# Attention on one Trainium2 core: the low halves of the probabilities, computed on two engines or on one

## The chip, the cores and the metric

The kernel runs on one core of a Trainium2 chip. The metric is the device time of one execution in microseconds (us), as the median of several runs. Besides these runs, one execution was recorded by the hardware profiler; all rows below come from it.

## What is computed

Two transformer-like blocks follow each other on 2048 tokens of width 128. Each block normalises its input, computes an attention and a gate from a mixture of experts, and adds their product to the input. Only the first block's attention is touched. Cut to what matters:

```python
H, HD, D = (16, 64, 128)             # x: (1, 2048, 128)
Q = (x @ Wq.T + bq).reshape(B, N, H, HD)
K = (x @ Wk.T + bk).reshape(B, N, H, HD)
V = (x @ Wv.T + bv).reshape(B, N, H, HD)
scores = jnp.einsum('bnhd,bmhd->bhnm', Q, K)
scores = scores * (SCALE * adaptive_scale)[None, :, None, None] / TEMP
w = jax.nn.softmax(scores, axis=-1)
attn = jnp.einsum('bhnm,bmhd->bnhd', w, V).reshape(B, N, H * HD)
y = x + (attn @ Wo.T + bo)
```

## The kernel before, in words

The scores of a head are a 2048 x 2048 matrix, held with the keys on the partitions. The kernel cuts it into units of 128 keys x 512 queries: 4 query blocks (`NB`) x 16 key tiles (`NT`) are 64 units (`STEPS`) of a head, and 16 heads (`H`) make 1024 (`UNITS`). Unit u is step k = u % 64 of head u // 64.

Each unit passes through three engines:

- TensorE computes the scores in two matmuls into one of two PSUM banks (lines 859 and 860).
- ScalarE takes the exponential into the f32 buffer `prob` (line 945).
- A probability is used as two 16-bit numbers. Its high part is read in place, as the upper 16 bits of the f32 word (`prob_high`, bf16). The low part, `prob - prob_high` rounded to f16, is computed by a helper (line 721) into `prob_low`. This subtraction is the split that the change is about: one instruction of 128 x 512 elements for a unit.
- TensorE multiplies both parts with the values, 12 matmuls (lines 808, 810 and 811), and accumulates the head's output.

There are `PBUF = 5` buffers of `prob` and `prob_low`. TensorE's order is written out by hand: at each step it issues the scores of unit u and then the product of unit u - `LAG`, with `LAG = 3`. Semaphores carry the rest: a split waits for its exponential (`exp_done`) and for the product that used its buffer five units ago (`pv_done`), and a product waits for its split.

Who splits is set by `ON_VECTOR = (3, 8, 13)`: units with u % 16 equal to 3, 8 or 13 are split by VectorE, 12 in a head, and the other 52 by GpSimd. VectorE counts its splits on `low_vector`, GpSimd on `low_pool`, and `lower_count` tells the product's wait which count to look for. GpSimd does nothing else in this stage once the 32 splits of the values are done.

VectorE works in the order of its program. In head h it also prepares head h + 1. At each step it has, in this order: the q_stack split of a projection (steps 1 to 4, line 1019, two operands in SBUF), the yT addition of the output projection (line 1001), the row maxima of two score banks (line 1030, 32 in a head, at steps 8 to 60), the copy and scaling of weights (step 62), the split of unit u - 1 if it is VectorE's, and at steps 3, 19, 35 and 51 the normalised contexts of a finished query block (lines 990 and 994). Whatever stands ahead of a split delays it, and a split that waits for its exponential holds up all behind it.

Some work comes in pairs of heads, by the table `TURN`. A "T" transposes contexts on TensorE (line 826), a "W" multiplies them with `Wo` (line 832), and VectorE adds the result to yT. Both use the score banks, so the scores two uses later wait for ScalarE's copy or for yT. An even head from 2 on has one T at step 6 and one W at step 8; an odd head from 1 to 13 has T at 21, 39 and 55 and W at 36, 52 and 60. In head 15 there is no next head to prepare, and so no maxima and no projections.

Of the kernel before, what the change touches and what calls it, by code (L numbers as in the profile page):

```python
# [18 lines left out]
ALU = mybir.AluOpType  # L19
# [6 lines left out]
NT = N // P  # L26
# [49 lines left out]
def base(eng, sem, value):  # L76


    key = (id(value.i), sem.name, value.times)
    if key not in BASES:  # L80
        register = eng.alloc_register(f"{sem.name}_base")
        eng.reg_mul(register, value.i, value.times)
        BASES[key] = eng.snap(register, donate=True)
    return BASES[key]


def ge(eng, sem, value):

    if isinstance(value, Count):
        value = value.value() if isinstance(value.i, int) else base(eng, sem, value) + value.plus  # L90
    if not (isinstance(value, int) and value <= 0):
        eng.wait_ge(sem, value)
# [178 lines left out]
def blk(t, b):  # L271
    return t[:, b * BLK:(b + 1) * BLK]
# [309 lines left out]
UNITS = H * STEPS  # L582
LAG = 3
PBUF = 5
# [4 lines left out]
V_BANKS = (2, 3)  # L589
PAIRS = NT * NB // 2  # L590

ON_VECTOR = (3, 8, 13)


PROJ_AT = {0: 0, 1: 1, 2: 2, 3: 3}
# [10 lines left out]
def max_pairs(k):  # L606

    done = lambda j: (max(0, min(j, MAX_TO) - MAX_FROM) * PAIRS + MAX_TO - MAX_FROM - 1) // (MAX_TO - MAX_FROM)
    return range(done(k), done(k + 1))
# [8 lines left out]

VALUE_UNITS = NT * 2
VALUES_AT = {NB + u * (STEPS - NB) // VALUE_UNITS: u for u in range(VALUE_UNITS)}  # L620


def lower_on_vector(u):
    return u % NT in ON_VECTOR


def lower_count(u, on_vector):

    return sum(lower_on_vector(e) == on_vector for e in range(u + 1))


def jobs_of(h):
# [24 lines left out]
def attention_of_first_block(nc, K):  # L657
# [4 lines left out]
    with ExitStack() as ctx:  # L662
        sb = lambda n, w, dt=F32, p=P: ctx.enter_context(nc.sbuf_tensor(n, [p, w], dt))
        sem = lambda n: ctx.enter_context(nc.semaphore(n))
# [12 lines left out]
        prob, prob_low = sb("prob", PBUF * BLK), sb("prob_low", PBUF * BLK, F16)  # L677
# [3 lines left out]
        prob_high = prob[:, :].bitcast(BF16).rearrange("p (n two) -> p n two", two=2)[:, :, 1]  # L681
# [18 lines left out]
        job_ready, job_done = sem("job_ready"), sem("job_done")  # L700
        split = sem("kq_split")
        max_mm, max_taken, top_ready = sem("max_mm"), sem("max_taken"), sem("top_ready")
        scored, exp_done, low_pool, low_vector, pv_done = (
            sem(n) for n in ("scored", "exp_done", "low_pool", "low_vector", "pv_done"))
        o_rz_ready, ctx_ready = sem("o_rz_ready"), sem("ctx_ready")
        block = ctx.enter_context(nc.Block())
        QM = 32
# [3 lines left out]
        def score_bank_free(eng, use):  # L711

            if USE_OF[use] >= len(S_BANKS):
                kind, n = SCORE_USES[USE_OF[use] - len(S_BANKS)]
                eng.wait_ge(exp_done if kind == "unit" else job_done, n + 1)

        def lower(eng, u, done):

            ge(eng, exp_done, u + 1)
            ge(eng, pv_done, u + 1 - PBUF)  # L720
            eng.tensor_tensor(blk(prob_low, u % PBUF), blk(prob, u % PBUF), blk(prob_high, u % PBUF),  # L721
                              ALU.subtract).then_inc(done, 1)

        def value(u, first):

            t, half = divmod(u, 2)
            return values[:, t, half * 8:half * 8 + 8, first:first + HD]

        def by_head(a):
            return a.rearrange("p (h d) -> p h d", d=HD)  # L730
# [60 lines left out]
        def _(pe):  # L791
            def pv(u):
                h, k = divmod(u, STEPS)
                nb, mt = divmod(k, NT)
                on_vector = lower_on_vector(u)
                pe.wait_ge(low_vector if on_vector else low_pool, lower_count(u, on_vector))
                if mt == 0:

                    ge(pe, ctx_ready, h * NB + nb - 1)
                if u == 0:  # L800
                    pe.wait_ge(v_low, VALUE_UNITS)
                    pe.wait_ge(constants_set, V_ONES_SET)
                at = u % PBUF * BLK
                buf = lambda t, j: t[:, at + j * P:at + (j + 1) * P]
                v = values[:, mt, h, :]
                for j in range(TPB):
                    o = O[:, nb % 2, j, :]
                    pe.matmul(o, buf(prob_high, j), v[:, 0:OW], start=(mt == 0 and j == 0), stop=False,  # L808
                              skip_group_check=True)
                    pe.matmul(o[:, 0:HD], buf(prob_high, j), v[:, OW:VW], start=False, stop=False, skip_group_check=True)  # L810
                    mm = pe.matmul(o, buf(prob_low, j), v[:, 0:OW], start=False, stop=(mt == NT - 1),  # L811
                                   skip_group_check=True)
                mm.then_inc(pv_done, 1)
# [77 lines left out]
            for h in range(-1, H):  # L891
                main, prep = h >= 0, h < H - 1
                for k in range(STEPS):
# [11 lines left out]
                    u = h * STEPS + k - LAG  # L905
                    if u >= 0:
                        pv(u)
            for u in range(UNITS - LAG, UNITS):
                pv(u)
# [53 lines left out]
        @block.gpsimd  # L963
        def _(pool):
            pool.memset(all_ones[:, :].bitcast(F32), 1.0).then_inc(constants_set, 1)
            pool.memset(v_bias[:, :].bitcast(F32), 0.0).then_inc(constants_set, 1)

            pool.wait_ge(constants_set, V_BIAS_SET)
            pool.memset(zeros[:, :], 0.0).then_inc(constants_set, 1)
            pool.wait_ge(constants_set, ZEROS_SET)  # L970
            for s in range(2):
                pool.memset(k_low[s][HD:HD + 1, :], 1.0).then_inc(constants_set, 1)

            pool.wait_ge(constants_set, K_ONES_SET)
            pool.memset(values[:, :, :, HD], 1.0).then_inc(constants_set, 1)
            for u in range(VALUE_UNITS):
                pool.wait_ge(v_high, u + 1)
                pool.tensor_tensor(value(u, HD + 1), by_head(blk(v32, u % PBUF)), value(u, 0),
                                   ALU.subtract).then_inc(v_low, 1)
            for u in range(UNITS):  # L980
                if not lower_on_vector(u):
                    lower(pool, u, low_pool)

        @block.vector
        def _(dve):
# [10 lines left out]
            def job(h, k):  # L996
                kind, n = jobs_of(h)[k]
                j = JOB[h, k]
                if kind == "W":
                    dve.wait_ge(job_ready, j + 1)  # L1000
                    dve.tensor_tensor(blk(yT, n), blk(yT, n), job_bank(j), ALU.add).then_inc(job_done, 1)
# [13 lines left out]
            def projection(g, n):  # L1015

                s = g % 2
                dve.wait_ge(proj_done, g * NB + n + 1)
                dve.tensor_tensor(blk(q_stack[s], n), kq32[n % 2][:, :], blk(k_stack[s], n), ALU.subtract).then_inc(split, 1)  # L1019

            def tops(g, n):
                dve.wait_ge(max_taken, g * PAIRS + (n + 1) * PAIRS // 2)
                half = maxima[:, n * NT * NB // 2:(n + 1) * NT * NB // 2].rearrange("p (t b) -> p t b", b=NB)
                dve.tensor_reduce(top[:, n * 8:(n + 1) * 8], half, AX_X, ALU.max).then_inc(top_ready, 1)

            def maximum(g, p):
                nt, mb = max_pair(p)
                at = M_BANK + 2 * (p % 2)
                dve.wait_ge(max_mm, g * PAIRS + p + 1)
                dve.reduce_max(maxima[:, nt * NB + mb:nt * NB + mb + 2], ps[:, at:at + 2, :], AX_X).then_inc(max_taken, 1)  # L1030
# [7 lines left out]
            for h in range(-1, H):  # L1038
                main, prep = h >= 0, h < H - 1
                for k in range(STEPS):  # L1040
                    u = h * STEPS + k
                    if prep and k - 1 in PROJ_AT:
                        projection(h + 1, PROJ_AT[k - 1])
                    if (h, k - 1) in JOB:
                        job(h, k - 1)
                    if prep:
                        for p in max_pairs(k):
                            maximum(h + 1, p)
                        if k in TOPS_AT:
                            tops(h + 1, TOPS_AT[k])  # L1050
                        if not main and k == STEPS - 1:
                            dve.tensor_scalar(yT[:, :], xnT[:, :], K.col(C_BO), None, ALU.add).then_inc(y_started, 1)
                            dve.wait_ge(y_started, 1)
                    if h + 2 < H and k == STEPS - 2:
                        weights(h + 2)
                    if u >= 1 and main and lower_on_vector(u - 1):
                        lower(dve, u - 1, low_vector)
                    if main and k % NT == LAG and u >= NT:
                        contexts(*divmod(u // NT - 1, NB))
            if lower_on_vector(UNITS - 1):  # L1060
                lower(dve, UNITS - 1, low_vector)
            contexts(H - 1, NB - 1)
            for k in TURN[0]:
                job(H, k)
# [503 lines left out]
```

## Time and profile before

| What | Value |
| --- | --- |
| Median of 3 runs | 1876.28 us (1875.26 to 1878.9) |
| Profiled execution | 1880.79 us |
| Span in the trace | 1878.9 us |
| Busy share of the span | TensorE 90%, VectorE 70%, ScalarE 58%, GpSimd 64% |
| First attention, heads 0 to 15 | 368.48 us to 1588.41 us of the span |

A row of a timeline has a start and a duration in us, the engine, the line in the kernel, the operation and its tiles; what stands in brackets is the engine's idle time before it and who ended that. Rows that follow each other with one form are merged (x3). PE is TensorE, DVE VectorE, ACT ScalarE, POOL GpSimd. Matmuls are pipelined: the record of one can reach into that of the next. The granted clock (PEclk) is a share of TensorE's full speed.

### The profile page before, as it was taken

To read this page: it belongs to the slowest core of one execution; us is meant where nothing else is said; L and a number is where in the kernel's file an instruction comes from. 1 tells how busy PE (TensorE), PEld (TensorE's weight loads), DVE (VectorE), ACT (ScalarE), POOL (GpSimd) and SP (SyncE) were. 2 spreads that over 40 slices of the span, in tenths; PEclk is the share of its full clock that TensorE was granted. 3 is DMA by queue.
4 is the path that set the end of the run, shared out by engine and by line. 5 is a ranking of instruction groups with operands and counts; after the bars stand their busy time and mean duration, and the time that the engine had idled before them with its cause. 6 is when DMAs were issued, how large, how long until landed. Compare 5 with 4: busy or idle time off the path is not lost. (4 is left out here: it accounts for less than half of the span.)

```text
span 1878.9 us, 44305 instructions
## 1 busy us (share of the span) xinstructions
PE 1684.3 (90%) x17733; PEld 996.8 (53%) x17733; DVE 1318.7 (70%) x1800; ACT 1085.4 (58%) x1888; POOL 1207.4 (64%) x1063
## 2 busy tenths in 40 slices
PE   4798894999999999999999999999999998498998
PEld 2576661345555555555555555555555555255886
DVE  5598886776767768667676676776867753653777
ACT  2487774755556555655556655555565566275554
POOL 2255553677767767767776776866776787023996
PEclk8699997999999999999999999999999999689999
DMA  1111101011010010100101101011010100002221
GB/s 58 58 57 67 45 23 44 4 28 31 2 33 13 21 33 2 32 15 20 31 2 32 26 7 33 2 31 28 7 31 2 31 2 20 17 1 79 77 84 54
DMA packets 42074, 55.68 MB, mean 30 GB/s; under 512 B 10106, under 2 KB 34818, under 8 KB 39683
## 3 DMA queue, kind: packets, MB, share of 16 engines
q1 hardware_dynamic: 41876, 52.93, 10.1%
q8 instruction: 137, 2.24, 0.5%
q14 instruction: 61, 0.50, 0.1%
HBM read 30.61 MB, written 1.19 MB: 17 GB/s over the span
## 5 line engine op out<-in xcount | busy, mean ns | idle before, releaser
L721 POOL TENSOR_TENSOR prob_low<-prob 128x512 f16<-128x512 f32 x832 | 889.5, 1091 | 327.6 <-ACT prob L945 323.6
L945 ACT ACTIVATE prob<-ps 128x512 f32<-128x512 f32 x1024 | 611.9, 600 | 507.2 <-PE ps L860 506.9
L1030 DVE TENSOR_REDUCE maxima<-ps 128x2 f32<-128x1024 f32 x512 | 625.3, 1223 | 238.6 <-PE ps L888 233.6
L808 PE MATMUL ps<-values,prob 128*128 128x65 f16 x4096 | 492.0, 195 | 22.1 <-DVE prob_low L721 20.2
L808 PEld LDWEIGHTS ps<-values,prob 128*128 128x128 bf16 x4096 | 382.0, 98 | 214.6 <-issue 60.3
L810 PE MATMUL ps<-values,prob 128*128 128x64 f16 x4096 | 487.7, 196 | 0.0
L811 PE MATMUL ps<-values,prob_low 128*128 128x65 f16 x4096 | 484.4, 193 | 0.0
L859 PE MATMUL ps<-q_stack,k_stack 128*128 128x512 f16 x1024 | 392.3, 383 | 39.5 <-ACT prob L945 19.3
L810 PEld LDWEIGHTS ps<-values,prob 128*128 128x128 bf16 x4096 | 387.5, 98 | 59.7 <-issue 5.0
L860 PE MATMUL ps<-q_row,k_low 65*128 65x512 f16 x1024 | 394.6, 385 | 0.0
L811 PEld LDWEIGHTS ps<-values,prob_low 128*128 128x128 f16 x4096 | 387.4, 100 | 0.0
L887 PE MATMUL ps<-k_stack,q_row 64*128 64x512 f16 x512 | 199.2, 391 | 0.2 <-DMA k_stack<-k_stack 0.2
L888 PE MATMUL ps<-k_stack,q_upper 64*128 64x512 f16 x512 | 199.2, 391 | 0.0
L721 DVE TENSOR_TENSOR prob_low<-prob 128x512 f16<-128x512 f32 x192 | 175.0, 912 | 27.0 <-ACT prob L945 26.9
L489 POOL TENSOR_TENSOR f_hidden<-f_hidden,f_weight 128x512 f32<-128x512 f32 x64 | 98.0, 1536 | 117.7 <-ACT f_hidden L471 117.7
L887 PEld LDWEIGHTS ps<-k_stack,q_row 64*128 64x128 f16 x512 | 47.3, 93 | 223.9 <-issue 127.8
L1483 POOL TENSOR_TENSOR f_product<-f_product,f_weight 128x512 f32<-128x512 f32 x72 | 121.3, 1709 | 53.0 <-DMA f_weight<-combine 41.2
L532 DVE TENSOR_TENSOR f_hidden_lo<-f_hidden,f_hidden_hi 128x512 fp32r<-128x512 f32 x128 | 130.3, 1057 | 0.0
L859 PEld LDWEIGHTS ps<-q_stack,k_stack 128*128 128x128 f16 x1024 | 99.4, 97 | 49.3 <-ACT prob L945 21.6
L1019 DVE TENSOR_TENSOR q_stack<-kq,k_stack 128x512 f16<-128x512 f32 x64 | 44.3, 692 | 100.6 <-ACT k_stack L935 100.6
L471 ACT ACTIVATE f_hidden<-ps,f_b 128x512 f32<-128x512 f32 x128 | 87.9, 688 | 42.2 <-PE ps L402 33.1
L860 PEld LDWEIGHTS ps<-q_row,k_low 65*128 65x128 f16 x1024 | 99.8, 98 | 0.1
(241 smaller groups left out, 2294.5 us busy)
## 6 DMA issues: line engine op xcount, KB each, us to landing
f_weight<-combine SPq DMA_DIRECT2D x17, 1024.0 KB, 4.7
f_w_raw<-in_f_w SPq DMA_DIRECT2D x16, 256.0 KB, 2.7
q_row<-k_stack SPq DMA_DIRECT2D x64, 64.0 KB, 2.0
q_upper<-k_stack SPq DMA_DIRECT2D x64, 64.0 KB, 2.0
k_stack<-k_stack SPq DMA_DIRECT2D x64, 64.0 KB, 2.0
k_low<-q_stack SPq DMA_DIRECT2D x16, 256.0 KB, 3.1
q_stack<-q_row SPq DMA_DIRECT2D x16, 256.0 KB, 3.0
f_w_raw<-in_f_w SPq DMA_DIRECT2D x27, 128.0 KB, 2.1
```

What stands on the lines that cost most here:

```text
L532: dve.tensor_tensor(blk(h_lo, k), blk(hr, k), blk(h_hi, k).bitcast(F32), ALU.subtract).then_inc(h_low, 1)
L721: eng.tensor_tensor(blk(prob_low, u % PBUF), blk(prob, u % PBUF), blk(prob_high, u % PBUF), ALU.subtract).then_inc(done, 1)
L808: pe.matmul(o, buf(prob_high, j), v[:, 0:OW], start=(mt == 0 and j == 0), stop=False, skip_group_check=True)
L810: pe.matmul(o[:, 0:HD], buf(prob_high, j), v[:, OW:VW], start=False, stop=False, skip_group_check=True)
L811: mm = pe.matmul(o, buf(prob_low, j), v[:, 0:OW], start=False, stop=(mt == NT - 1), skip_group_check=True)
L859: pe.matmul(unit_bank(u), k_stack[s][:, m], blk(q_stack[s], nb), start=True, stop=False)
L860: pe.matmul(unit_bank(u), k_low[s][0:HD + 1, m], blk(q_row[s], nb)[0:HD + 1, :], start=False, stop=True).then_inc(scored, 1)
L887: pe.matmul(bank(at), q_row[s][0:HD, q], blk(k_stack[s], mb)[0:HD, :], start=True, stop=True)
L888: pe.matmul(bank(at + 1), q_upper[s][HD:P, q], blk(k_stack[s], mb + 1)[HD:P, :], start=True, stop=True).then_inc(max_mm, 1)
L945: act.activation(blk(prob, u % PBUF), unit_bank(u), ACT.Exp).then_inc(exp_done, 1)
L1030: dve.reduce_max(maxima[:, nt * NB + mb:nt * NB + mb + 2], ps[:, at:at + 2, :], AX_X).then_inc(max_taken, 1)
L1483: pool.tensor_tensor(blk(hu, k), blk(hu, k), blk(cb[s], b), ALU.mult).then_inc(h_ready, 1)
```

## The change

`ON_VECTOR`, its two helpers and the second semaphore go. GpSimd splits all 1024 units in their order, VectorE none, and each product waits for one count, `low_done`.

```diff
-ON_VECTOR = (3, 8, 13)
...
-def lower_on_vector(u):
-    return u % NT in ON_VECTOR
-
-
-def lower_count(u, on_vector):
-
-    return sum(lower_on_vector(e) == on_vector for e in range(u + 1))
...
-        def lower(eng, u, done):
-
-            ge(eng, exp_done, u + 1)
-            ge(eng, pv_done, u + 1 - PBUF)
-            eng.tensor_tensor(blk(prob_low, u % PBUF), blk(prob, u % PBUF), blk(prob_high, u % PBUF),
-                              ALU.subtract).then_inc(done, 1)
...
-                on_vector = lower_on_vector(u)
-                pe.wait_ge(low_vector if on_vector else low_pool, lower_count(u, on_vector))
+                pe.wait_ge(low_done, u + 1)
...
             for u in range(UNITS):
-                if not lower_on_vector(u):
-                    lower(pool, u, low_pool)
+                pool.wait_ge(exp_done, u + 1)
+                ge(pool, pv_done, u + 1 - PBUF)
+                pool.tensor_tensor(blk(prob_low, u % PBUF), blk(prob, u % PBUF), blk(prob_high, u % PBUF),
+                                   ALU.subtract).then_inc(low_done, 1)
...
-                    if u >= 1 and main and lower_on_vector(u - 1):
-                        lower(dve, u - 1, low_vector)
                     if main and k % NT == LAG and u >= NT:
                         contexts(*divmod(u // NT - 1, NB))
-            if lower_on_vector(UNITS - 1):
-                lower(dve, UNITS - 1, low_vector)
```

VectorE's order in an odd head around the split of unit 35, from step 35 to step 41 (`contexts` are the normalised outputs, `maxima` is the reduction of two score banks, `yT` the addition of a W, `top` the maximum over a row's parts). Before:

```order
L990 RECIPROCAL o_rz<-ps 128x4
L994 TENSOR_TENSOR contexts<-ps,o_rz 128x4x64
L1030 TENSOR_REDUCE maxima<-ps 128x2
L721 TENSOR_TENSOR prob_low<-prob 128x512
L1001 TENSOR_TENSOR yT<-yT,ps 128x512
L1030 TENSOR_REDUCE maxima<-ps 128x2 x3
L1024 TENSOR_REDUCE top<-maxima 128x8
```

With the change:

```order
L973 RECIPROCAL o_rz<-ps 128x4
L977 TENSOR_TENSOR contexts<-ps,o_rz 128x4x64
L1013 TENSOR_REDUCE maxima<-ps 128x2
L984 TENSOR_TENSOR yT<-yT,ps 128x512
L1013 TENSOR_REDUCE maxima<-ps 128x2 x3
L1007 TENSOR_REDUCE top<-maxima 128x8
```

The split that stood between a maximum and yT is gone; the order of the rest is the same.

VectorE's order in the same head around the split of unit 51, from step 50 on. Before:

```order
L1030 TENSOR_REDUCE maxima<-ps 128x2 x3
L990 RECIPROCAL o_rz<-ps 128x4
L994 TENSOR_TENSOR contexts<-ps,o_rz 128x4x64
L721 TENSOR_TENSOR prob_low<-prob 128x512
L1001 TENSOR_TENSOR yT<-yT,ps 128x512
L1030 TENSOR_REDUCE maxima<-ps 128x2 x3
```

With the change (x6 are the maxima of steps 43 to 51, which a split of unit 45 divided before):

```order
L1013 TENSOR_REDUCE maxima<-ps 128x2 x6
L973 RECIPROCAL o_rz<-ps 128x4
L977 TENSOR_TENSOR contexts<-ps,o_rz 128x4x64
L984 TENSOR_TENSOR yT<-yT,ps 128x512
L1013 TENSOR_REDUCE maxima<-ps 128x2 x5
```

The split between contexts and yT is gone, and yT follows contexts.

GpSimd's whole part in the first attention is the same row before and after, apart from its count (`values<-prob,values` are the splits of the values, ahead of head 0). Before:

```order
L978 TENSOR_TENSOR values<-prob,values 128x8x64 x32
L721 TENSOR_TENSOR prob_low<-prob 128x512 x832
L662 UNCONDITIONAL_BRANCH
```

With the change:

```order
L959 TENSOR_TENSOR values<-prob,values 128x8x64 x32
L964 TENSOR_TENSOR prob_low<-prob 128x512 x1024
L652 UNCONDITIONAL_BRANCH
```

The 192 splits join GpSimd's one queue, each in its place among the others; TensorE's instructions and their order do not change.

## Rows read from the trace of the kernel before

**Rows 1.** The page: busy time of each engine, its share of the span, instructions.
```profile
PE 1684.3 (90%) x17733; PEld 996.8 (53%) x17733; DVE 1318.7 (70%) x1800; ACT 1085.4 (58%) x1888; POOL 1207.4 (64%) x1063
```

**Rows 2.** Busy time by stretch, heads 0, 1, 7, 10, 11 and 15.
```profile
core 0: us, PE busy (x) PEld busy (x) DVE busy (x) ACT busy (x) POOL busy (x), PEclk, DMA share, GB/s
368.48:445.25 76.77, 71.47 (x938) 37.79 (x939) 55.16 (x62) 44.66 (x76) 56.79 (x52) 0.96 0.09 20
445.25:526.65 81.40, 76.45 (x992) 41.68 (x993) 56.19 (x65) 45.05 (x78) 55.17 (x53) 0.96 0.08 19
...
909.35:990.74 81.39, 76.42 (x993) 41.59 (x994) 56.20 (x65) 45.04 (x78) 55.17 (x53) 0.96 0.08 19
...
1144.96:1218.96 74.00, 71.02 (x980) 38.51 (x981) 54.96 (x63) 43.96 (x76) 55.85 (x53) 1.00 0.09 22
1218.96:1299.23 80.27, 75.31 (x993) 41.10 (x994) 56.30 (x65) 45.05 (x78) 55.38 (x53) 0.98 0.08 19
...
1527.55:1588.41 60.86, 58.98 (x950) 38.15 (x950) 16.10 (x23) 39.79 (x67) 56.87 (x54) 1.00 0.01 3
```

**Rows 3.** Waits of heads 0 to 14 (368.48 to 1527.5): us, times, longest.
```profile
POOL prob_low L721 <- ACT prob L945: 320.4, 321, 2.6
...
PE ps L808 <- DVE prob_low L721: 20.2, 39, 1.1
...
PE ps L859 <- DVE yT L1001: 18.1, 28, 1.2
```

**Rows 4.** Timeline of head 11, steps 5 and 6, TensorE.
```profile
1226.11 0.38 PE L860 MATMUL ps<-q_row,k_low 65*128 65x512 f16 x1
1226.33 0.19 PE L808 MATMUL ps<-values,prob 128*128 128x65 f16 x1
...
1227.71 0.39 PE L859 MATMUL ps<-q_stack,k_stack 128*128 128x512 f16 x1 [0.85 <-ACT prob L945]
1227.93 0.38 PE L860 MATMUL ps<-q_row,k_low 65*128 65x512 f16 x1
1229.39 0.21 PE L808 MATMUL ps<-values,prob 128*128 128x65 f16 x1 [1.08 <-DVE prob_low L721]
```

**Rows 5.** Timeline of the same steps: ScalarE, VectorE, GpSimd.
```profile
1225.19 0.64 ACT L945 ACTIVATE prob<-ps 128x512 f32<-128x512 f32 x1
...
1227.20 0.69 DVE L1019 TENSOR_TENSOR q_stack<-kq,k_stack 128x512 f16<-128x512 f32 x1 [0.58 <-ACT k_stack L935]
1227.81 1.53 DVE L721 TENSOR_TENSOR prob_low<-prob 128x512 f16<-128x512 f32 x1
...
1227.73 3.50 POOL L721 TENSOR_TENSOR prob_low<-prob 128x512 f16<-128x512 f32 x3 [2.59 <-ACT prob L945]
```

**Rows 6.** Head 15: three GpSimd splits, two exponentials; the page's groups of splits.
```profile
1562.37 3.04 POOL L721 TENSOR_TENSOR prob_low<-prob 128x512 f16<-128x512 f32 x3 [0.33 <-ACT prob L945]
...
1528.18 0.60 ACT L945 ACTIVATE prob<-ps 128x512 f32<-128x512 f32 x1 [0.63 <-PE ps L860]
1528.99 0.60 ACT L945 ACTIVATE prob<-ps 128x512 f32<-128x512 f32 x1 [0.21 <-PE ps L860]
...
L721 POOL TENSOR_TENSOR prob_low<-prob 128x512 f16<-128x512 f32 x832 | 889.5, 1091 | 327.6 <-ACT prob L945 323.6
...
L721 DVE TENSOR_TENSOR prob_low<-prob 128x512 f16<-128x512 f32 x192 | 175.0, 912 | 27.0 <-ACT prob L945 26.9
```

**Rows 7.** Timeline of head 11, steps 36 to 38 and 52 to 54, VectorE and TensorE.
```profile
1265.84 0.68 DVE L721 TENSOR_TENSOR prob_low<-prob 128x512 f16<-128x512 f32 x1
1266.43 0.68 DVE L1001 TENSOR_TENSOR yT<-yT,ps 128x512 f32<-128x512 f32 x1
...
1267.17 0.39 PE L859 MATMUL ps<-q_stack,k_stack 128*128 128x512 f16 x1 [1.24 <-DVE yT L1001]
...
1284.41 1.47 DVE L721 TENSOR_TENSOR prob_low<-prob 128x512 f16<-128x512 f32 x1
1285.81 0.67 DVE L1001 TENSOR_TENSOR yT<-yT,ps 128x512 f32<-128x512 f32 x1
...
1286.54 0.39 PE L859 MATMUL ps<-q_stack,k_stack 128*128 128x512 f16 x1 [0.49 <-DVE yT L1001]
```

More of the change, by code:

```diff
@@ L702, in attention_of_first_block @@
         max_mm, max_taken, top_ready = sem("max_mm"), sem("max_taken"), sem("top_ready")
-        scored, exp_done, low_pool, low_vector, pv_done = (
-            sem(n) for n in ("scored", "exp_done", "low_pool", "low_vector", "pv_done"))
+        scored, exp_done, low_done, pv_done = (sem(n) for n in ("scored", "exp_done", "low_done", "pv_done"))
         o_rz_ready, ctx_ready = sem("o_rz_ready"), sem("ctx_ready")
```

## The prediction

> **What bounds the kernel now.** I read the page first for the engine sums: over the whole span TensorE is busy 90%, VectorE 70%, GpSimd 64% [rows 1]. That is an average over stages, and only one stage holds the edited code, so next I cut the first attention into its 16 heads, from the first score product of a head to that of the next [rows 2]. Head 0 starts at 368.48 us and head 15 ends at 1588.41 us: 1219.9 us of the span. An even head takes 74.0 us at a granted clock of 1.00, an odd one 80.3 us at 0.98 or 81.4 us at 0.96, and head 15, in which there is no next head to prepare, 60.9 us. In an even head TensorE is busy 71.0 of 74.0 us, VectorE 55, GpSimd 56. So TensorE sets the pace in heads 0 to 14, and the other two have about 18 us to spare in each. In head 15 it is closer: GpSimd 56.9 of 60.9 us.
>
> Then the waits of heads 0 to 14 [rows 3]: TensorE stood idle for a split (prob_low) of VectorE 39 times, 20.2 us in all, and 28 times for VectorE's yT, 18.1 us. It waited on the PE row for no split of GpSimd in these heads. GpSimd itself waited 321 times for the exponential, 320.4 us.
>
> The timeline says why VectorE's splits are late though it has time [rows 4, 5]. In head 11 the exponential of unit 3 ends at 1225.83. VectorE is in order, and the q_stack split of the fourth projection, which starts at 1227.20, stands ahead. The split of unit 3 starts at 1227.81 and takes 1.53 us, since GpSimd runs a split beside it; the product of unit 3 starts at 1229.39. GpSimd had been idle for 2.59 us before 1227.73, as unit 3 was not its own.
>
> **The change, part by part.** The orders show that TensorE's, ScalarE's and SP's work stays; 192 splits leave VectorE, and GpSimd has 1024 in place of 832. PBUF and LAG stay, so no buffer is freed later than its product.
>
> (a) TensorE's waits for VectorE's splits, heads 0 to 14. The matmul records overlap: a score matmul of 0.38 us is followed by the product after 0.22 us (1226.11 to 1226.33), so an idle time in a row is 0.16 us less than the delay. In head 11: 1229.39 - 1227.93 - 0.22 = 1.24 us, where the row says 1.08 idle [rows 4]. All 39: between 20.2 and 20.2 + 39 x 0.16 = 26.4 us [rows 3]. I take **26**, since the rows looked at have such a tail. 7 of the 39 are at unit 3 of the odd heads, 32 at units 3, 19, 35 and 51 of the eight even ones; that leaves (26 - 7 x 1.24) / 32 = 0.54 us for each of these.
>
> Would GpSimd have been ready? Alone, it starts a split each 1.00 us: three take 3.04 us and one 1.04, (3.04 - 1.04) / 2 [rows 6]. For unit 3 of head 11 it is idle when the exponential ends at 1225.83 and would be done by 1226.95; the product would start at 1227.93 + 0.22 = 1228.15. The tightest place is the next unit: its split starts at 1227.73 and, alone, ends at 1228.77; A unit of scores and product without maxima lasts 0.80 us on TensorE (in head 15 two exponentials start at 1528.18 and 1528.99 [rows 6]), so TensorE would ask for it at 1228.95. 0.18 us is left. Over a head, 64 splits x 1.00 = 64 us lie beside 72 us or more of TensorE. The 12 splits x 15 heads added, 180 us, are less than the 320 us that GpSimd stood waiting for exponentials [rows 3].
>
> (b) What VectorE does sooner. In odd heads the split of unit 35 stands ahead of the yT addition that frees a score bank: they start at 1265.84 and 1266.43, and TensorE's next scores start at 1267.17, after an idle 1.24 us [rows 7]. Without the split yT starts at 1265.84, 0.59 us sooner. The split of unit 51 takes 1.47 us from 1284.41 and yT follows at 1285.81; TensorE idles 0.49, with the tail 0.65 us, and without the split yT would be done before TensorE asks. 7 odd heads x (0.59 + 0.65) = **8.7 us**. The third yT of an odd head follows a maximum, not a split: its wait stays.
>
> (c) The clock. All seven odd heads (1 to 13) show a fall of the granted clock to its lower level (1.2 of 2.4 GHz) right behind the wait at unit 3: 0.98 in five of them (head 11 stands for these), 0.96 in heads 1 and 7. The even heads 2 to 14, where a context transpose fills part of that wait, stay at 1.00 [rows 2]. With the 1.24 us gone an odd head has less idle there than an even one has now, so I expect the falls to go. Price from above: (1 - 0.96) x 81.4 x 2 + (1 - 0.98) x 80.3 x 5 = 6.5 + 8.0 = 14.5 us. From below: head 7 is 1.12 us longer than head 11 for 0.02 more, and nine such steps (two each in heads 1 and 7, one in five heads) are 10.1 us. I take **12.3**, the middle.
>
> (d) Head 15. With no maxima TensorE needs about 0.80 us for a unit, GpSimd 1.00, so GpSimd sets the pace. The first exponential ends at 1528.18 + 0.60 [rows 6], 1.23 us into the head. Then 0.08 to the first split, 63 starts of 1.00, 1.04 for the last, 0.5 for the last product: 65.85 us against 60.86 [rows 2]: **+5.0**. Less is excluded by the 1.00; with the mean of all splits of before, 1.091 us [rows 6], it would be 63 x 1.091 + 2.85 = 71.6, +10.7. I take 5.0: most contended splits of before ran beside a split of VectorE, and these are gone.
>
> Everything behind head 15 is untouched. VectorE's 175 us of removed busy time are worth nothing beyond (a) to (c).
>
> Sum: -26 - 8.7 - 12.3 + 5.0 = **-42.0 us**. The profiled execution took 1880.8 us (span 1878.9), 4.5 us above the median of the runs shown, 1876.28; it would come to 1838.8, and the median to **1834**.
>
> A rule speaks against the change. A GpSimd split takes 1.04 us (the last of the three above) against 0.68 us on VectorE with nothing beside it [rows 6, 7]; 192 x 0.36 = 69 us more engine time. The Trainium skill, GPSIMD Engine Reference (Engine selection), says elementwise work belongs on VectorE, as GpSimd is about twice as slow for two inputs; the trace has 1.5 times. Were all of that added time waited for, the kernel would end near 1876 + 69 = 1945 us, an estimate; how that could come about is rival 3. By the rows it is hidden, except in head 15.
>
> **The rivals.**
> 1. The falls of the clock stay. For: the wait for an exponential just ahead, 0.85 us before the scores at 1227.71 [rows 4], remains. Against: it stands in the even heads too, beside part of the wait that goes, and they stay at 1.00. Without (c): 1834 + 12.3 = 1846.
> 2. The wait at unit 3 comes back one unit on. For: the 0.18 us of split 4; anything late by that (a slower split, a later exponential, a transfer that the maxima of step 8 need) refills it. Price: of the 26 us, unit 3 has 7 x 1.24 in odd heads and 8 x 0.54 in even ones, 13.0; with the falls staying, 1834 + 13.0 + 12.3 = 1859.
> 3. Slower: GpSimd becomes the bound in all heads. Place: its in-order queue beside what VectorE still does with two SBUF operands (four q_stack splits, a yT). It decides from 74.0 / 64 = 1.16 us per split on. With 1.25, between 1.00 and the 1.5 that a split beside VectorE's took (3.50 less two steps of 1.00) [rows 5], a head takes 80: eight even heads +6.0, odd ones 0, head 15 +19: about +67, 1943 us. Against: while VectorE reduces maxima out of PSUM the splits take 1.04.
> 4. The gains and head 15 cancel: within the noise.
>
> **How the numbers follow.** A run of this kernel can tell 0.2% (3.8 us) from no change. Forecast 0.63, rival 1 0.17, rival 2 0.10, rival 3 0.07, rival 4 0.03. Faster is the first three, 0.90; same 0.03; slower 0.07. Range: at the good end (a) 26.4, (c) 14.5 and head 0's own fall of (1 - 0.96) x 76.8 = 3.1, about 1828, less 2 for the median's own spread: 1826. At the other end the falls stay, (a) is 20.2 and (d) 10.7: 1876.3 - 20.2 - 8.7 + 10.7 = 1858. Rivals 2 to 4 are left outside, 0.20.
>
> **What would show it.** Right: no wait of TensorE for a split in heads 0 to 14, even heads near 72 us, odd ones near 76.5 at clock 1.00, head 15 at 65 to 66 us with GpSimd busy all through; a split's mean near 1.04 us. (c) wrong: odd heads still at 0.98. (d) wrong: head 15 beyond 67. The whole wrong: TensorE's waits for GpSimd's splits spread over heads 0 to 14.

## The result, and the profile after

The changed kernel takes 1833.53 us in the median of 4 runs (1832.23 to 1835.7), the kernel before 1875.78 us (1875.26 to 1878.9, 4 runs, one more than in the table ahead): a ratio of 0.9773, 95% interval 0.9756 to 0.9789. That is 42.3 us less; the forecast was 1834 us, 42.0 us less.

The page of the changed kernel has these two rows in place of those of [rows 1] and [rows 6]:

```profile
PE 1666.1 (91%) x17733; PEld 991.6 (54%) x17733; DVE 1175.1 (64%) x1608; ACT 1086.9 (59%) x1888; POOL 1363.1 (74%) x1255
...
L964 POOL TENSOR_TENSOR prob_low<-prob 128x512 f16<-128x512 f32 x1024 | 1044.4, 1042 | 124.3 <-ACT prob L926 123.0
```

GpSimd has 192 instructions more, and its mean split fell from 1.091 to 1.042 us: no split runs beside one of VectorE any longer. The heads show where the time went. Busy time by stretch, heads 0, 1, 7, 10, 11 and 15, columns as in [rows 2]:

```profile
368.24:439.45 71.21, 67.94 (x938) 36.79 (x939) 46.69 (x50) 44.72 (x76) 65.97 (x64) 1.00 0.09 21
439.45:515.51 76.06, 73.27 (x992) 40.55 (x993) 47.68 (x54) 45.11 (x78) 65.52 (x65) 1.00 0.09 20
...
882.85:958.82 75.97, 73.18 (x992) 40.41 (x993) 47.65 (x54) 45.08 (x77) 65.47 (x65) 1.00 0.09 20
...
1106.54:1178.24 71.70, 70.23 (x981) 38.74 (x981) 46.50 (x51) 44.00 (x76) 65.25 (x65) 1.00 0.10 22
1178.24:1254.26 76.02, 73.24 (x992) 40.52 (x993) 47.67 (x54) 45.09 (x77) 65.51 (x65) 1.00 0.09 20
...
1473.89:1539.73 65.84, 63.76 (x950) 36.38 (x950) 4.49 (x11) 39.82 (x68) 65.25 (x66) 1.00 0.01 2
```

An even head went from 74.0 to 71.7 us, an odd one from 80.3 or 81.4 to 76.0, head 0 from 76.8 to 71.2, and the clock is 1.00 in all of them. Head 15 went the other way, from 60.9 to 65.8 us, with GpSimd busy for 65.25 of them.

The place of [rows 4, 5], steps 6 to 8 of head 11, TensorE and GpSimd:

```profile
1187.21 0.38 PE L841 MATMUL ps<-q_row,k_low 65*128 65x512 f16 x1
1187.43 0.19 PE L789 MATMUL ps<-values,prob 128*128 128x65 f16 x1
...
1188.24 0.20 PE L789 MATMUL ps<-values,prob 128*128 128x65 f16 x1
...
1185.18 1.06 POOL L964 TENSOR_TENSOR prob_low<-prob 128x512 f16<-128x512 f32 x1 [0.77 <-ACT prob L926]
1187.01 3.06 POOL L964 TENSOR_TENSOR prob_low<-prob 128x512 f16<-128x512 f32 x3 [0.77 <-ACT prob L926]
```

The split of unit 3 runs from 1185.18 to 1186.24, and its product follows the scores after the usual 0.22 us, at 1187.43: the 1.24 us are gone. The first of the three splits from 1187.01 on, that of unit 4, takes 1.06 us by itself and ends at 1188.07; product 4 starts at 1188.24, 0.17 us later. The waits from 367 to 1484 us (heads 0 to 14 and the first 10 us of head 15), as in [rows 3]:

```profile
POOL prob_low L964 <- ACT prob L926: 123.0, 278, 1.1
...
PE ps L840 <- DVE yT L984: 10.4, 21, 0.6
```

TensorE's matmuls have no wait for a split left there; its weight loads, which overlap the matmuls, still wait 66 times for one, 16.3 us in all, where they waited 91 us before. Of the 28 waits for yT 21 remain. GpSimd's waiting fell from 320 to 123 us, 197 us less for 180 splits.

### The profile page after: what moved, and what is told of

Same layout as the page of the kernel before. It is cut to its first block and busy times, and to the rows that moved or that the text cites. A ratio compares the mean times of both kernels' runs of the same rounds, so it can differ in the third digit from the quotient of the medians.

```text
span 1831.8 us, 44305 instructions
## 1 busy us (share of the span) xinstructions
PE 1666.1 (91%) x17733; PEld 991.6 (54%) x17733; DVE 1175.1 (64%) x1608; ACT 1086.9 (59%) x1888; POOL 1363.1 (74%) x1255
## 5 line engine op out<-in xcount | busy, mean ns | idle before, releaser
L964 POOL TENSOR_TENSOR prob_low<-prob 128x512 f16<-128x512 f32 x1024 | 1044.4, 1042 | 124.3 <-ACT prob L926 123.0
L789 PE MATMUL ps<-values,prob 128*128 128x65 f16 x4096 | 487.0, 194 | 2.1 <-POOL prob_low L964 1.3
L791 PE MATMUL ps<-values,prob 128*128 128x64 f16 x4096 | 482.7, 195 | 0.0
L792 PE MATMUL ps<-values,prob_low 128*128 128x65 f16 x4096 | 479.4, 192 | 0.0
L840 PE MATMUL ps<-q_stack,k_stack 128*128 128x512 f16 x1024 | 387.7, 379 | 31.9 <-ACT prob L926 20.6
L841 PE MATMUL ps<-q_row,k_low 65*128 65x512 f16 x1024 | 389.9, 381 | 0.0
L462 ACT ACTIVATE f_hidden_hi<-f_hidden 128x512 fp32r<-128x512 f32 x128 | 79.8, 625 | 10.0 <-POOL f_hidden L489 10.0
```

What stands on the lines that cost most here:

```text
L840: pe.matmul(unit_bank(u), k_stack[s][:, m], blk(q_stack[s], nb), start=True, stop=False)
L841: pe.matmul(unit_bank(u), k_low[s][0:HD + 1, m], blk(q_row[s], nb)[0:HD + 1, :], start=False, stop=True).then_inc(scored, 1)
L964: pool.tensor_tensor(blk(prob_low, u % PBUF), blk(prob, u % PBUF), blk(prob_high, u % PBUF), ALU.subtract).then_inc(low_done, 1)
```

## The experiments

**One: head 15 shared again.** VectorE's list of the kernel before, in head 15 alone:

```diff
-    return u % NT in ON_VECTOR
+    return u // STEPS == H - 1 and u % NT in ON_VECTOR
```

> VectorE splits units 3, 8 and 13 of each 16 in head 15 alone; heads 0 to 14 leave every split to GpSimd. Theory (GpSimd sets the pace of head 15 only, at 1.00 us for a split): head 15 goes back from 65.8 to 60.9 us, heads 0 to 14 keep their 71.7 and 76.0 us, and the time falls by 5.0 us from 1833.5 to 1828.5. Rival (head 15's end is hidden by the work behind it, or VectorE's splits cost as much as they relieve): 1833 to 1834.

Measured: 1828.56 us (1828.2 to 1833.61, 5 runs), 0.9747 of before (0.9725 to 0.9769). Heads 0 and 15 by stretch:

```profile
369.56:442.33 72.77, 69.51 (x939) 37.47 (x940) 46.72 (x50) 44.67 (x76) 66.37 (x64) 0.98 0.09 21
...
1477.11:1537.97 60.86, 58.98 (x950) 38.17 (x950) 16.08 (x23) 39.78 (x68) 57.02 (x54) 1.00 0.01 2
```

Head 15 is back at 60.86 us, and the median falls by the same 5.0 us: nothing behind it hides that term. The intervals of this ratio and of the first one overlap, so it is the stretch of head 15 that shows it. Head 0 shows a fall of the clock (0.98) with no split on VectorE, so head 0 can fall without it.

**Two: unit 3 alone on VectorE.**

```diff
-    return u % NT in ON_VECTOR
+    return u // STEPS < H - 1 and u % STEPS == 3
```

> VectorE splits unit 3 of heads 0 to 14 alone. Theory (the wait at unit 3 is 1.24 us in odd heads and 0.71 in even ones, and it is what lets the clock fall): even heads 72.4 us at clock 1.00, odd heads 71.7 + 4.3 + 1.2 plus 1.1 to 1.6 for each fall, so 78.4 to 80 at 0.96 to 0.98; head 0 at 0.96 again; time 1833.5 + 5.7 + 8.7 + about 13 = 1861 (1855 to 1865). Rival (the falls came from the other waits of VectorE): odd heads 77.3 us at clock 1.00, time 1848.

Measured: 1863.22 us (1859.06 to 1864.92, 4 runs), 0.9918 of before (0.9892 to 0.9944). Heads 1, 3, 10 and 11 by stretch:

```profile
446.60:523.91 77.31, 73.44 (x992) 40.48 (x993) 49.12 (x55) 45.06 (x78) 65.15 (x64) 1.00 0.09 20
...
596.32:676.41 80.09, 76.23 (x993) 41.72 (x994) 49.12 (x55) 45.06 (x78) 65.28 (x64) 0.96 0.08 19
...
1131.39:1203.80 72.41, 70.41 (x980) 38.68 (x981) 47.97 (x52) 43.96 (x75) 64.62 (x64) 1.00 0.10 22
1203.80:1282.49 78.69, 74.84 (x993) 41.15 (x993) 49.13 (x55) 45.05 (x78) 65.28 (x64) 0.98 0.09 20
```

The even head grew by 0.71 us. Heads 1 and 13, which happen to have no fall here, show the wait by itself; in head 1 it is 77.31 - 76.06 = 1.25 us. The other five of the seven odd heads have falls, and head 0 has too (0.93); head 11 with 0.98 is 78.69 - 77.31 = 1.4 us longer, head 3 with 0.96 2.8 us. So this wait lets the clock fall, though not every time, and a step of 0.02 costs 1.4 us.

**Three: units 19, 35 and 51 alone on VectorE.**

```diff
-    return u % NT in ON_VECTOR
+    return u // STEPS < H - 1 and u % STEPS in (19, 35, 51)
```

> VectorE splits units 19, 35 and 51 of heads 0 to 14 alone. Theory: even heads get back 0.48 + 0.40 + 0.48 = 1.4 us (73.1), odd heads the 0.59 + 0.65 = 1.2 us of the two yT additions that stand behind a split (77.3), the clock stays at 1.00; time 1833.5 + 8 x 1.36 + 7 x 1.24 = 1853. Rival (the falls of the clock came from these waits): odd heads at 0.98, time 1863 or more. Rival (the yT waits of odd heads come from the maxima alone): odd heads stay at 76.0, time 1844.

Measured: 1854.45 us (1853.45 to 1856.08, 4 runs), 0.988 of before (0.9856 to 0.9904). Heads 10 and 11:

```profile
1119.66:1192.77 73.11, 70.66 (x980) 38.59 (x981) 49.63 (x54) 43.99 (x76) 63.51 (x62) 1.00 0.10 22
1192.77:1270.06 77.29, 73.41 (x992) 40.57 (x993) 50.82 (x57) 45.09 (x78) 63.10 (x62) 1.00 0.09 20
```

+1.4 us in the even head, +1.3 in the odd one, clock 1.00: both rivals are out. These waits cost their own length and no clock.

**Four: yT ahead of the maximum.** The changed kernel, with VectorE's addition one step earlier:

```diff
-                    if (h, k - 1) in JOB:
-                        job(h, k - 1)
+                    if (h, k) in JOB:
+                        job(h, k)
                     if prep:
                         for p in max_pairs(k):
```

> As the changed kernel, but VectorE adds yT in the step of its product, ahead of that step's maximum, in place of one step later. Theory (the waits that are left at yT, 0.80 us twice in an odd head and 0.37 us once in an even one, come from the maximum that stands ahead): odd heads 76.0 - 1.6 = 74.4, even heads 71.3, time 1833.5 - 7 x 1.6 - 7 x 0.37 = 1820. Rival (TensorE then waits as long for the maximum that comes later): 1833.

Measured: 1821.81 us (1820.76 to 1822.99, 4 runs), 0.9707 of before (0.9684 to 0.973). Heads 11 and 10 by stretch:

```profile
1170.53:1244.93 74.40, 72.90 (x992) 40.41 (x993) 48.13 (x53) 45.09 (x78) 65.26 (x65) 1.00 0.09 21
1098.99:1170.53 71.54, 70.20 (x980) 38.60 (x981) 47.95 (x53) 44.00 (x76) 65.48 (x65) 1.00 0.10 22
```

The timeline of step 36 of head 11, TensorE and VectorE, where [rows 7] begin in the kernel before:

```profile
1211.97 1.02 PE L813 MATMUL ps<-contextsT,a_wo 128*128 128x512 f32 x2
...
1213.03 0.69 DVE L984 TENSOR_TENSOR yT<-yT,ps 128x512 f32<-128x512 f32 x1
1213.64 1.22 DVE L1013 TENSOR_REDUCE maxima<-ps 128x2 f32<-128x1024 f32 x1
```

yT starts about when its product ends (1211.97 + 1.02), and the maximum comes after it. The two waits for yT that an odd head of the changed kernel still had came from that order: the odd head lost 1.6 us. The even head lost only 0.16 us where 0.37 were expected.

**Five and six: how much slower may GpSimd be?** A memset behind each split, 64 columns, then 192. The lines for 64 columns:

```diff
...
+                ge(pool, spare_set, u - 3)
+                pool.memset(spare[:, u % 4 * 64:u % 4 * 64 + 64], 0.0).then_inc(spare_set, 1)
```

> As the changed kernel, with a memset of 64 columns (into a spare tile that nothing reads) behind each of GpSimd's 1024 splits. It makes GpSimd's step s longer than 1.00 us; s is read from the trace. Theory (TensorE paces heads 0 to 14, GpSimd head 15, and a head of GpSimd's lasts 64 x s): even heads stay at 71.7 us as long as s is below 71.7 / 64 = 1.12, odd heads at 76.0 below 1.19; head 15 grows to 64 x s + 1.8. With s near 1.10 only head 15 moves, by 6 us, and the time is 1840. Rival (GpSimd is on the edge in every head, for it only has 0.18 us at the tightest unit): every head grows by 64 x (s - 1.00), the time by about 100 us.

> The same with a memset of 192 columns. Theory: with s near 1.3 all heads are at GpSimd's pace of 64 x s = 83 us, the time is 1833.5 + 8 x 11.5 + 7 x 7.2 + 18 = 1994 and TensorE waits for splits in every head; with another s the heads are at 64 x s all the same. Rival (there is slack left beyond that): even heads stay below 64 x s.

Measured, one execution each: 1882.1 us with s = 1.083, 1994.8 us with s = 1.196. Heads 10, 11 and 15 of the first, and heads 10 and 15 of the second:

```profile
1136.12:1208.08 71.96, 70.53 (x980) 38.58 (x981) 46.78 (x48) 43.95 (x75) 68.39 (x127) 1.00 0.10 22
1208.08:1289.72 81.64, 75.87 (x993) 41.17 (x993) 51.44 (x57) 45.37 (x78) 71.37 (x131) 0.96 0.08 19
1515.30:1587.72 72.42, 65.68 (x950) 35.38 (x950) 4.49 (x11) 39.79 (x67) 71.91 (x134) 1.00 0.01 2
```

```profile
1201.62:1284.40 82.78, 76.25 (x981) 38.30 (x981) 50.72 (x52) 44.43 (x75) 75.49 (x127) 0.96 0.08 20
...
1618.97:1699.13 80.16, 66.72 (x950) 35.55 (x950) 4.49 (x11) 39.76 (x68) 79.76 (x134) 1.00 0.01 2
```

s is the median distance of two splits' starts. With s = 1.083 an even head and head 15 are near what was expected (72.0 for 71.7, and 72.4 for 64 x 1.083 + 1.8 = 71.1), but the odd heads are 5.6 us longer, and the kernel is as slow as the one before. The 1994.8 us agree with the expected 1994 by cancelling: head 10 is 6 us above 64 x 1.196 = 76.5. Neither theory nor rival had this. The timeline at the end of head 10 with s = 1.083 (VectorE, TensorE, ScalarE, GpSimd):

```profile
1205.92 5.93 DVE L992 CAST w_high<-w_kq 128x128 f16<-128x128 f32 x1
...
1212.24 0.61 PE L851 MATMUL ps<-xn_high,w_high 128*128 128x512 f16 x1 [3.56 <-DVE w_low L996]
...
1206.27 0.60 ACT L927 ACTIVATE prob<-ps 128x512 f32<-128x512 f32 x1 [0.21 <-PE ps L842]
...
1208.47 1.04 POOL L965 TENSOR_TENSOR prob_low<-prob 128x512 f16<-128x512 f32 x1
...
1211.62 0.16 POOL L968 MEMSET spare<- 128x64 f32 x1
```

VectorE's cast of the next weights (128 x 128, 0.2 to 0.4 us in most heads before) takes 5.93 us and ends at 1211.85, just after GpSimd's queue runs dry at 1211.78. TensorE waits 3.56 us for the subtraction behind it, and the clock falls to 0.96. At this point GpSimd is behind: the exponential of unit 62 ends at 1206.87, and its split starts 1.6 us later, at 1208.47, when the next one is ready too.

**Nine and ten: another filler.** In place of the memset a subtraction of 16 or 80 columns:

```diff
-                pool.memset(spare[:, u % 4 * 64:u % 4 * 64 + 64], 0.0).then_inc(spare_set, 1)
+                pool.tensor_tensor(spare[:, u % 4 * 16:u % 4 * 16 + 16], xnT[:, 0:16], xnT[:, BLK:BLK + 16],
+                                   ALU.subtract).then_inc(spare_set, 1)
```

> As the changed kernel, with a subtraction of 16 columns (two tiles that have long been ready, into a spare tile that nothing reads) behind each of GpSimd's splits, in place of the memset of the run with s = 1.083. In that run VectorE's cast of the weights took 5.9 us at the end of each even head, where GpSimd never paused, and TensorE waited 3.6 us for it at the start of each odd head; in the changed kernel it takes at most 0.87. Theory (the cast is held off because of the memsets; between instructions that read SBUF it gets in): with s near 1.1 the cast stays near 1 us, odd heads at 76.0 us, even heads at 72.0, head 15 at 64 x s + 1.8; the time is 1840 to 1842. Rival (it is held off as long as GpSimd never pauses, whatever it runs): the cast takes 5 us or more again, odd heads 81 us, the time 1880.

> The same with a subtraction of 80 columns. Theory (memset at fault): with s near 1.25 every head is at GpSimd's pace, even and odd heads at 64 x s = 80 us (in the run with s = 1.196 they were 82.7 and 84.5, 6 to 8 us above 64 x 1.196 = 76.5), the cast near 1.5 us. Rival (no pause at fault): heads 6 us or more above 64 x s, the cast at 5 to 7 us.

Measured, one execution each: 1944.2 us with s = 1.177, 2103.9 us with s = 1.309. Heads 10 and 11 of the first by stretch, then its casts by tile (x16: shortest, median and longest in ns), then head 10 of the second:

```profile
1173.70:1250.28 76.58, 73.25 (x981) 37.36 (x982) 47.21 (x48) 43.98 (x76) 74.06 (x127) 1.00 0.09 21
1250.28:1334.28 84.00, 76.88 (x993) 40.47 (x994) 51.87 (x57) 45.27 (x77) 77.13 (x131) 0.96 0.08 18
```

```profile
L993 DVE CAST w_high<-w_kq x16: 207/954/6743, 309.6 to 1492.6; 128x128 f16<-128x128 f32 x16
```

```profile
1268.70:1358.90 90.20, 77.89 (x980) 38.02 (x981) 52.56 (x52) 44.37 (x76) 83.64 (x129) 0.96 0.08 18
```

Both times of the first expectation were worked out for a step near 1.1 and do not apply at 1.177. By the cast the rival holds: it takes up to 6.7 us beside subtractions too, and head 10 of the second is 6.4 us above 64 x 1.309 = 83.8. The memset as such was not at fault. What was not separated: in all these runs a second instruction, always ready, stands behind each split, so GpSimd's step and its number of queued instructions grew together.

**Eleven: the cast on ScalarE.** As five, with the f16 copy issued by ScalarE at step 62:

```diff
...
-                dve.tensor_copy(w_high[s][:, :], w_kq[s][:, :]).then_inc(head_step, 1)
...
+            def rounding(g):
+                s = g % 2
+                act.wait_ge(w_loaded[s], g // 2 * 32 + 32)
+                act.activation(w_high[s][:, :], w_kq[s][:, :], ACT.Copy).then_inc(w_rounded, 1)
...
```

> As the run with a memset of 64 columns behind each split (s = 1.083), but ScalarE makes the f16 copy of the weights at step 62, in place of VectorE's cast. Theory (the odd heads' 5.4 us there are this one cast, held off by GpSimd; an operation with two SBUF operands, the w_low subtraction, only waits for the split that runs): w_low and the scalings take 0.15 to 1.1 us each, odd heads go back from 81.6 to 76.0 at clock 1.00, the time from 1882 to 1842. Rival (whatever VectorE reads beside a GpSimd that never pauses is held off): the wait moves to w_low or to a scaling, odd heads stay at 80 us or more, 1880.

Measured, one execution: 1881.0 us. Head 11 by stretch, then the timeline of the end of head 10, VectorE and GpSimd:

```profile
1206.78:1288.37 81.59, 76.17 (x993) 41.23 (x993) 50.82 (x54) 45.72 (x79) 71.35 (x131) 0.96 0.08 19
```

```profile
1204.98 5.55 DVE L1004 TENSOR_TENSOR w_low<-w_kq,w_high 128x128 f16<-128x128 f32 x1 [0.23 <-ACT w_high L924]
...
1210.32 0.16 POOL L977 MEMSET spare<- 128x64 f32 x1
```

My theory fell: the wait moved to the subtraction with two SBUF operands, 5.55 us in place of 0.29, and again it ends (1210.53) just after GpSimd's last instruction (1210.48). Beside splits with a filler behind them, each of the two operations is held off until no ready split is left on GpSimd. The first scaling of one column, in the same place, was not (0.14 us). Moving the whole weight preparation off VectorE, or to a step where GpSimd has no queue, was not tried.

**Seven and eight: what beats both.** Experiment four with head 15 shared as in experiment one, and then with an even spacing:

```diff
+    return u // STEPS == H - 1 and u % NT in ON_VECTOR
...
+    return u // STEPS == H - 1 and u % NT in (3, 7, 11, 15)
```

> Heads 0 to 14 with all splits on GpSimd and yT ahead of the maximum; VectorE splits units 3, 8 and 13 of each 16 in head 15. Theory: the two gains lie in different heads and add up, 1821.8 - 5.0 = 1817; head 15 at 60.9 us. Rival: one hides part of the other, 1819 to 1822.

> As the one before, but in head 15 VectorE splits units 3, 7, 11 and 15 of each 16, evenly spaced, 16 in place of 12. Theory (GpSimd's queue is what is left in head 15): 48 splits at 1.00 us and 16 of them 0.25 us longer beside VectorE's are 52 us, below TensorE's 56, so head 15 falls to 57 to 58 us and the time to 1814. Rival (VectorE's contended split of 1.5 us is late itself at every fourth unit): head 15 at 60 us or more.

Measured: 1816.81 us (1815.75 to 1818.09), 0.9684 of before (0.9659 to 0.971), and 1815.06 us (1813.92 to 1815.85), 0.9671 (0.9646 to 0.9696), 4 runs each. Head 15 of the one and of the other:

```profile
1462.36:1523.45 61.09, 59.11 (x950) 38.23 (x950) 15.43 (x23) 39.73 (x67) 56.17 (x54) 1.00 0.01 2
```

```profile
1461.77:1521.14 59.37, 58.78 (x950) 38.05 (x950) 23.35 (x27) 39.82 (x68) 53.49 (x50) 1.00 0.01 3
```

The gains add up. The even spacing wins 1.7 us of head 15, where I expected 3 to 4 (why it is not more is not shown); the intervals of the two ratios overlap, so the ranking of these two rests on that head.

## Why the prediction was right, step by step

- **(a) TensorE's waits for VectorE's splits**, 26 us: right. In the even heads 2.3 us each (2.2 forecast as 4 x 0.54); experiment two gives 0.71 of them to unit 3, experiment three 1.4 to the others. In the odd heads experiment two shows the 1.25 us (1.24 forecast).
- **(b) yT behind the splits**, 0.59 + 0.65 = 1.24 us in an odd head: right, 1.27 us in experiment three (77.29 - 76.02). That the waits behind a maximum stay was right, and experiment four removed them.
- **(c) The clock**, 12.3 us: right in cause and a little small. All odd heads are at 1.00; a step costs 1.4 us where the middle of my bounds was 12.3 / 9 = 1.37. The seven odd heads lost 31.8 us in all, where (a), (b) and (c) gave 8.7 + 8.7 + 12.3 = 29.7. Rival 1 is out for heads 1 to 14. I priced nothing for head 0, which fell too: it lost 5.6 us (76.8 to 71.2), where four waits of 0.54 were forecast. Experiment one shows that its gain is not certain: one fall came back there.
- **(d) Head 15**, +5.0 us: 65.84 against the 65.85 worked out.
- **Rivals 2 and 4** did not come; the 0.18 us of split 4 were 0.17.
- **Rival 3** did not come in this kernel: beside VectorE's q_stack splits GpSimd's splits stay at 1.03 to 1.13 us. The rival named one instruction wrongly (yT reads one operand in SBUF, its other one is in PSUM), and it had the wrong side: what was held off in experiments five, six and nine to eleven was VectorE's preparation of the next weights, and TensorE waited for that. I also put the rival's point far wrong. I wrote that GpSimd decides from 1.16 us per split on, the mean of a head. At a step of 1.083 with a memset behind each split all of the gain is already gone (experiment five): 6.6 us in head 15, and about 5 us in each odd head, behind the cast at step 62 of the head before. So the mean over a head does not tell the margin. How much longer a split alone, with nothing behind it, may become is not shown by any run.

The sum needs a caution. Execution against execution in the traces, the span fell by 1878.9 - 1831.8 = 47.1 us, 5 us more than my terms: about 3.4 of that in head 0, the rest in small parts of the other heads, less 1.6 us by which the work behind head 15 was longer (290.5 against 292.1 us; it lies between 290.0 and 293.9 us in the traces of the experiments, so this is spread and not the change). The recorded execution of before was itself 5 us above the median of its runs, the one after was at its median. What the other runs of before did differently is not shown by any trace, but their mean granted clock is on record: of eighteen such runs, the fastest (1871.86 us) had 0.963 and the slowest (1883.12 us) 0.954, which fits more and fewer falls of the clock. So the agreement of 1834 and 1833.5 is closer than the terms deserve, and in part luck.

## What to carry to other kernels

Work that is late on a faster engine because it stands in that engine's order can be better on a slower engine that is idle at that moment: read who waits for it last, not what it costs. Look at each stage by itself; here the same move gained in 15 heads and lost 5 us in the last, and undoing it there alone kept both. When an engine's slack is to be used up, compare its step with the pace in the densest stretch, and list what other engines do beside it once its instructions queue up.

## What the runs showed of the hardware

A VectorE instruction that reads SBUF can be held off by GpSimd for many of GpSimd's instructions, not only for the one that runs. With a memset behind each split and ready splits in GpSimd's queue, VectorE's cast and subtraction of 128 x 128 took 5.9 and 5.6 us, and ended when GpSimd had run dry. In the changed kernel the same two waited for about one split at most. The 16 of each by tile (ns: shortest, median, longest):

```profile
L989 DVE CAST w_high<-w_kq x16: 207/498/872, 308.6 to 1399.8; 128x128 f16<-128x128 f32 x16
L993 DVE TENSOR_TENSOR w_low<-w_kq,w_high x16: 291/293/1075, 308.8 to 1400.7; 128x128 f16<-128x128 f32 x16
```

But GpSimd does not pause there either. The timeline at the end of head 10 in the changed kernel, GpSimd and VectorE:

```profile
1172.49 8.15 POOL L964 TENSOR_TENSOR prob_low<-prob 128x512 f16<-128x512 f32 x8 [0.18 <-ACT prob L926]
...
1176.68 1.07 DVE L993 TENSOR_TENSOR w_low<-w_kq,w_high 128x128 f16<-128x128 f32 x1
1177.67 0.99 DVE L995 TENSOR_TENSOR kq_cols<-head_cols,kq_cols 128x1 f32<-128x1 f32 x1
```

Eight splits follow each other in 8.15 us. The subtraction and the second scaling of a column (0.99 us in place of 0.15) each wait for one split and get in at its end, though the next split follows at once. So it is not enough that GpSimd never pauses. Two things differ from the runs with long waits: there a second instruction stands behind each split, and in experiment five the splits start 1.1 to 1.6 us after their exponentials, here 0.1 to 0.5 us. Experiment six speaks for the first: in head 11 its last splits start 0.3 to 0.7 us after their exponentials, about as here, and the cast takes 5.3 us. Its casts by tile:

```profile
L992 DVE CAST w_high<-w_kq x16: 207/5332/7091, 309.5 to 1534.1; 128x128 f16<-128x128 f32 x16
```

No run has a deep queue of splits without a filler, so the cause of the long waits stays open between the two.

The Trainium skill, SBUF — State Buffer (Who interferes with whom), says that the two engines exclude each other, for a whole instruction, when VectorE runs a cast in its two-port mode or reads two SBUF operands beside a GpSimd instruction that reads SBUF. The longest subtraction of the changed kernel, 1.075 us, agrees with that. Whether the cast ran in that mode no row shows. The 5.9 us are longer than any one GpSimd instruction there (1.04 us): the measurement says that a waiting VectorE instruction can be passed over at the end of a GpSimd instruction, several times in a row.

A split of 128 x 512 starts every 1.00 us on GpSimd when the next one is ready. A memset of 64 columns behind it adds 0.08 us to the step, a subtraction of 16 columns 0.18 us.
